# A layer front interleaved with attention tiles: the recurrence placed beside the coupling network, and the last output projection in another bank

### Which function is being tuned?

```python
# front: s = attn(xn), g = silu(ffn(xn)), x = x + s * g
h = _ln(x, ln1_w, ln1_b)
xxx = h + (h - x_shifted) * ts
k, v, r = xxx @ Wk.T, xxx @ Wv.T, sigmoid(xxx @ Wr.T)
x = x + r * _wkv(time_first, k, v)            # the recurrence, a scan over 1024 tokens
h2 = _ln(x, ln2_w, ln2_b)
...
gf = _global_net(mean of xn over the tokens)  # three small products
out = xn
for _ in range(3):                            # three cycles
    tf = _coupling_net(out, w1, b1, w2, b2, w3, b3, w4, b4)   # gelu, gelu, gelu, sigmoid
    coupling = 0.1 + adaptive_range * (0.7 * gf + 0.3 * tf - 0.5) * 2.0
    out = out + coupling * _twist(out)
# then one attention over 1024 tokens, gated by two layers of windowed attention (8 heads) with MLP
for l in range(2):
    o = local_attention(q, k, v)
    x = x + o @ wo
    ...                                       # layer norm, MLP
```

### What does the change do?

The front's products for k, v and r are made right after the normalised input, and the recurrence's steps on DVE and ACT are given places 11 to 35, where the first two cycles of the network now have 20 to 39. So the network's cycles 0 and 1 write to other buffers (parts of `ff`) instead of `k_c`, `v_c`, `aa` and `e_a`, which the recurrence holds. The third cycle follows the second at once, and the rest of the front comes 11 places earlier. The two halves of the front exchange their PSUM banks (`6 + c` becomes `7 - c` throughout). In the layers, the last tile's output projection goes to bank 3 instead of bank 4, and no longer waits for the addition of the tile before it.

```diff
+        cn_bufs = (ff[:, 0, :], ff[:, 1, 0:HALF], ff[:, 1, HALF:T], ff[:, 2, :])
+
+        def cn_buffers(cy):
+
+            return cn_bufs if cy < 2 else (k_c, v_c, aa, e_a)
...
-        WKV0 = 37
-        CYCLE_AT, SECOND, OUT0 = (17, 27, WKV0 + 14), WKV0 + 24, WKV0 + 47
+        CYCLE_AT, SECOND, OUT0 = (20, 30, 40), 50, 73
...
 # TensorE, block0
+                for c in range(2):
+                    yield from place.until(10 + c)
+                    pe.wait_ge(xn_c.sem, xn_c.at(b, c + 1))
+                    pe.wait_ge(mixed.sem, mixed.at(b, c + 1))
+                    product(w("wk"), z_c, c).then_inc(k_ps.sem, 1)
...
+                yield from place.until(13)
+                pe.wait_ge(k_sb.sem, k_sb.at(b, 2))
+                mm(ps[:, 6, :], w("wv"), z_c[:, cols(0)], start=True, stop=True).then_inc(v_ps.sem, 1)
...
-                yield from network((0, 1))
-                for c in range(2):
-                    yield from place.until(WKV0 + c)
-                    pe.wait_ge(cycle[c].sem, cycle[c].at(b, 6))
-                    product(w("wk"), z_c, c).then_inc(k_ps.sem, 1)
...
-                yield from network((2,))
+                yield from network(range(CYCLES))
...
 # TensorE, layers
-                    if i:
+                    if 0 < i < NT - 1:
                         pe.wait_ge(y_tile.sem, y_tile.at(li, i))
                     for hp in range(PAIRS):
-                        last = mm(ps[:, 4, 0:P], wo[:, hp, :], o_ring[:, i % 2, hp, :], start=(hp == 0), stop=(hp == PAIRS - 1))
+                        last = mm(ps[:, 3 if i == NT - 1 else 4, 0:P], wo[:, hp, :], o_ring[:, i % 2, hp, :], start=(hp == 0), stop=(hp == PAIRS - 1))
...
 # ScalarE, block0: second_exps() and gates() hold the recurrence's later functions
+                    for c in range(2):
+                        yield from place.until(at + 3 + c)
+                        if cy == 0 and c:
+                            second_exps()
...
 # VectorE, block0
+                for at, c in ((13, 0), (15, 1)):
+                    yield from place.until(at)
+                    recurrence_top(c)
...
+                for at, step_of, c in ((18, recurrence_sum, 0), (19, recurrence_sum, 1), (22, recurrence_parts, 0), (23, recurrence_parts, 1),
+                                       (25, recurrence_values, 0), (26, recurrence_values, 1)):
+                    yield from place.until(at)
+                    step_of(c)
+                yield from network(0)
+                for at, c in ((32, 0), (34, 1)):
+                    yield from place.until(at)
+                    recurrence_out(c)
+                yield from network(1)
+                yield from network(2)
```

More of the change, by code:

```diff
@@ L391, in turn4 @@
                 for i in range(4):
-                    last = nc.tensor.transpose(ps[:, 6 + c, i * P:(i + 1) * P], tiles(4 * c + i), ident)
+                    last = nc.tensor.transpose(ps[:, 7 - c, i * P:(i + 1) * P], tiles(4 * c + i), ident)
                 return last
@@ L415, in block0 @@
                 mm(ps[:, 7, 1:2], w("gc2", 64), g1[0:64, :], start=True, stop=True).then_inc(gc_ps.sem, 1)
+                yield from place.until(15)
+                pe.wait_ge(v_sb.sem, v_sb.at(b, 1))
+                product(w("wv"), z_c, 1).then_inc(v_ps.sem, 1)
                 yield from place.until(16)
@@ L418, in block0 @@
                 mm(ps[:, 7, 2:3], w("gc3", 32), g2[0:32, :], start=True, stop=True).then_inc(gc_ps.sem, 1)
+                yield from place.until(17)
+                pe.wait_ge(v_sb.sem, v_sb.at(b, 2))
+                product(w("wr"), z_c, 1).then_inc(r_ps.sem, 1)
+                yield from place.until(18)
+                pe.wait_ge(gc_sb.sem, gc_sb.at(b, 3))
+                product(w("wr"), z_c, 0).then_inc(r_ps.sem, 1)
                 def network(cycles):
                     for cy in cycles:
-                        at = CYCLE_AT[cy]
+                        at, (k_n, v_n, a_n, _) = CYCLE_AT[cy], cn_buffers(cy)
                         for c in range(2):
@@ L439, in network @@
                                 lo = c * HALF + q * 256
-                                last = mm(ps[q * 64:(q + 1) * 64, 6 + c, 0:256], w("cn2"), k_c[:, lo:lo + 256], start=True, stop=True)
+                                last = mm(ps[q * 64:(q + 1) * 64, 7 - c, 0:256], w("cn2"), k_n[:, lo:lo + 256], start=True, stop=True)
                             last.then_inc(cn_ps.sem, 1)
@@ L454, in network @@
                             for h in range(2):
-                                last = mm(ps[:, 6 + c, h * 256:(h + 1) * 256], cn4_half[rows, h, :], aa[rows, 0:256], start=True, stop=True)
+                                last = mm(ps[:, 7 - c, h * 256:(h + 1) * 256], cn4_half[rows, h, :], a_n[rows, 0:256], start=True, stop=True)
                             last.then_inc(cn_ps.sem, 1)
@@ L502, in block0 @@
                         pe.wait_ge(kc_sq.sem, kc_sq.at(b, 2 * j + c + 1))
-                        last = mm(ps[:, 6 + c, :], w("wcv")[:, j * P:(j + 1) * P], relus[j][:, cols(c)], start=(j == 0), stop=(j == 3))
+                        last = mm(ps[:, 7 - c, :], w("wcv")[:, j * P:(j + 1) * P], relus[j][:, cols(c)], start=(j == 0), stop=(j == 3))
                     last.then_inc(vv_ps.sem, 1)
@@ L525, in block0 @@
                     for i in range(4):
-                        last = mm(ps[:, 6 + c, i * P:(i + 1) * P], xn1[:, (4 * c + i) * P:(4 * c + i + 1) * P], w("av"), start=True, stop=True)
+                        last = mm(ps[:, 7 - c, i * P:(i + 1) * P], xn1[:, (4 * c + i) * P:(4 * c + i + 1) * P], w("av"), start=True, stop=True)
                     last.then_inc(va_ps.sem, 1)
@@ L819, in block0 @@
                 fn(g1[0:64, :], ps[0:64, 7, 0:1], ACT.Gelu, bias=v("gc_b1", 64), scale=1.0 / T).then_inc(gc_sb.sem, 1)
+                yield from place.until(14)
+                act.wait_ge(v_ps.sem, v_ps.at(b, 1))
+                fn(v_c[:, cols(0)], ps[:, 6, :], ACT.Copy).then_inc(v_sb.sem, 1)
                 yield from place.until(15)
@@ L822, in block0 @@
                 fn(g2[0:32, :], ps[0:32, 7, 1:2], ACT.Gelu, bias=v("gc_b2", 32)).then_inc(gc_sb.sem, 1)
+                yield from place.until(16)
+                act.wait_ge(v_ps.sem, v_ps.at(b, 2))
+                fn(v_c[:, cols(1)], ps[:, 6, :], ACT.Copy).then_inc(v_sb.sem, 1)
+                for c in range(2):
+                    act.wait_ge(wkv[c].sem, wkv[c].at(b, 3))
+                    fn(e_a[:, cols(c)], e_a[:, cols(c)], ACT.Exp).then_inc(wkv_exp.sem, 1)
+                    fn(e_b[:, cols(c)], e_b[:, cols(c)], ACT.Exp).then_inc(wkv_exp.sem, 1)
                 yield from place.until(17)
@@ L825, in block0 @@
                 fn(tg[:, :], ps[:, 7, 2:3], ACT.Tanh, bias=dv("half_gc_b3"), scale=0.5).then_inc(gc_sb.sem, 1)
[L826 to L849, removed]
@@ L850, in block0 @@
-                yield from network((0, 1))
-                for c in range(2):
[L852 to L865, removed]
-                for c in range(2):
-                    yield from place.until(WKV0 + 7 + c)
+                for n, c in enumerate((1, 0)):
+                    yield from place.until(18 + n)
+                    act.wait_ge(r_ps.sem, r_ps.at(b, n + 1))
+                    fn(r_c[:, cols(c)], ps[:, 7 - c, :], ACT.Tanh, scale=0.5).then_inc(r_sb.sem, 1)
@@ L868, in block0 @@
+                yield from place.until(20)
+                for c in range(2):
                     tables(ACT.Ln)
@@ L871, in block0 @@
                     fn(h_pad[:, cols(c, 1)], e_a[:, cols(c)], ACT.Ln).then_inc(wkv_ln.sem, 1)
-                for c in range(2):
-                    yield from place.until(WKV0 + 9 + c)
-                    act.wait_ge(wkv[c].sem, wkv[c].at(b, 8))
-                    fn(e_a[:, cols(c)], e_a[:, cols(c)], ACT.Exp).then_inc(wkv_exp2.sem, 1)
-                    fn(e_b[:, cols(c)], e_b[:, cols(c)], ACT.Exp).then_inc(wkv_exp2.sem, 1)
-                for c in range(2):
-                    fn(z_c[:, cols(c)], z_c[:, cols(c)], ACT.Tanh, bias=dv("half_u"), scale=0.5).then_inc(wkv_gate.sem, 1)
@@ L879, in block0, with second_exps, gates @@
-                yield from network((2,))
+                def second_exps():
+                    for c in range(2):
+                        act.wait_ge(wkv[c].sem, wkv[c].at(b, 8))
+                        fn(e_a[:, cols(c)], e_a[:, cols(c)], ACT.Exp).then_inc(wkv_exp2.sem, 1)
+                        fn(e_b[:, cols(c)], e_b[:, cols(c)], ACT.Exp).then_inc(wkv_exp2.sem, 1)
+                def gates():
+                    for c in range(2):
+                        fn(z_c[:, cols(c)], z_c[:, cols(c)], ACT.Tanh, bias=dv("half_u"), scale=0.5).then_inc(wkv_gate.sem, 1)
@@ new lines, in network @@
+                def network(cy):
+                    at, (k_n, v_n, a_n, e_n) = CYCLE_AT[cy], cn_buffers(cy)
+                    for c in range(2):
+                        yield from place.until(at + 1 + c)
```

(98 more changed lines are left out.)

51 lines of the change are left out of this document (21 added, 30 removed).

### Where does the old version spend its time?

The page is one execution under the profiler, slowest core; times in us unless marked ns, Lnnn a source line. Parts: engine busy times, 40 slices in busy tenths (PEclk is TensorE's granted clock), DMA queues, the critical chain, the costliest instruction groups (busy, mean ns, idle before and its releaser), DMA issues.

```text
span 3127.2 us, 44946 instructions
## 1 busy us (share of the span) xinstructions
PE 2449.9 (78%) x16656; PEld 1461.4 (47%) x16656; DVE 1975.8 (63%) x3475; ACT 1760.5 (56%) x2969; POOL 862.6 (28%) x452
## 2 busy tenths in 40 slices
PE   4588787886878868887788777887788887878877
PEld 2255354553545535455354443544445444454544
DVE  5546676576755767467674676736767377772755
ACT  4446556465555645566455665646655475553644
POOL 0114151141502315033150322404233041420532
PEclk9799898998989989998899988999888998889989
DMA  2001000110001001000010100001010010100110
GB/s 71 0 25 29 14 21 13 35 26 18 19 11 39 23 18 30 18 22 23 21 26 18 25 23 21 23 18 25 22 25 20 18 28 19 25 19 21 33 28 16
DMA packets 49467, 72.69 MB, mean 23 GB/s; under 512 B 6480, under 2 KB 23248, under 8 KB 48976
## 3 DMA queue, kind: packets, MB, share of 16 engines
q1 hardware_dynamic: 49232, 69.57, 8.7%
HBM read 33.90 MB, written 4.19 MB: 12 GB/s over the span
## 4 chain that ended last, share of the span: by engine, by line
PE 45%; DVE 20%; issue 17%; ACT 12%; POOL 4%; SPq 0%; DVEq 0%; DMA 0%; ACTq 0%; POOLq 0%
PE ps L547 6%; PE ps L399 5%; PE ps L668 4%; PE ps L559 3%; PE ps L630 3%; PE ps L675 3%; ACT big L783 3%; PE ps L642 3%; PE ps L620 2%; PE ps L585 2%; PE ps L586 2%; ACT L783 2%; POOL work L1545 2%; DVE den L1405 2%; PE ps L503 2%
## 5 line engine op out<-in xcount | busy, mean ns | idle before, releaser
L783 ACT ACTIVATE big<-ps 128x512 f32<-128x512 f32 x896 | 495.2, 596 | 491.5 <-PE ps L585 163.0
L1549 POOL TENSOR_TENSOR work<-work,big 128x1024 f32<-128x1024 f32 x128 | 303.8, 2374 | 1436.2 <-DVE big L1385 1426.6
L1545 POOL TENSOR_TENSOR work<-work,rden 128x1024 f32<-128x1024 f32 x128 | 245.7, 1920 | 665.2 <-DVE rden L1407 665.2
L1390 DVE TENSOR_REDUCE ssq<-big 128x16 f32<-128x1024 f32 x128 | 155.1, 1212 | 159.2 <-ACT big L783 158.8
L1553 POOL TENSOR_TENSOR work<-work,rn 128x1024 f32<-128x1024 f32 x128 | 249.4, 1948 | 10.0
L642 PE MATMUL ps<-ff,layer_w 128*128 128x128 f32 x1024 | 167.5, 315 | 78.4 <-DVE y L1412 62.3
L668 PE MATMUL ps<-work,mlp_w 128*128 128x512 f32 (+1 forms) x384 | 205.3, 669 | 25.3 <-ACT work L783 24.6
L642 PEld LDWEIGHTS ps<-ff,layer_w 128*128 128x128 f32 x1024 | 153.9, 224 | 119.3 <-issue 110.6
L1405 DVE TENSOR_REDUCE den<-work 128x8 f32<-128x1024 f32 x128 | 155.8, 1217 | 83.2 <-ACT work L783 82.9
L783 ACT ACT_TABLE_LOAD x158 | 202.7, 1283 | 2.8
L630 PEld LDWEIGHTS ps<-big,v_shift 128*64 128x64 f32 x2048 | 143.1, 147 | 110.4 <-issue 109.5
(11 more groups left out here) (214 smaller groups left out, 5352.1 us busy)
## 6 DMA issues: line engine op xcount, KB each, us to landing
v_shift<-v_win SPq DMA_DIRECT2D x240, 128.0 KB, 2.3
layer_w<-in_layers SPq DMA_DIRECT2D x64, 256.0 KB, 3.3
mlp_w<-in_mlps SPq DMA_DIRECT2D x16, 533.0 KB, 3.7
x_in<-in_x SPq DMA_DIRECT2D x8, 512.0 KB, 4.7
out<-work SPq DMA_DIRECT2D x8, 512.0 KB, 3.7
big<-in_table SPq DMA_DIRECT2D x1, 2048.0 KB, 9.9
front_w<-in_front SPq DMA_DIRECT2D x1, 1408.0 KB, 5.6
work<-in_mask SPq DMA_DIRECT2D x1, 256.0 KB, 4.0
```

Source lines behind the costliest of these rows:

```text
L783: return nc.scalar.activation(out, in_, func, **more)
L1545: add(p, p, each(rden[:, i % 2, :], P), ALU.mult).then_inc(p_norm.sem, 1)
L1549: add(rot[:, i % 2, :], rot[:, i % 2, :], rot_sin, ALU.add).then_inc(rot_sum.sem, 1)
```

### How long did it take before?

| what | value |
|---|---|
| time, median of 3 runs (range) | 3129.37 us (3128.78 to 3129.74) |
| the profiled execution's own time | 3128.99 us |
| its span | 3127.2 us |
| busy: PE, DVE, ACT, POOL | 2449.9, 1975.8, 1760.5, 862.6 us |
| table loads of ACT | 158, 1283 ns each |
| the chain of waits, by engine | PE 45%, DVE 20%, issue 17%, ACT 12%, POOL 4% |
| tiles of layer 0 with a front beside them: from the first to the eighth rotation on POOL | 595.07 to 686.05 us |
| the same without a front (last batch) | 2888.04 to 2953.88 us |

### What happened to the run time?

New time over old: 1.0215, so slower.

The changed kernel takes 3196.04 us (median of four runs, 3193.78 to 3198.05) against 3129.51 us before (3128.78 to 3129.74): the ratio is 1.0215, 95% interval 1.0201 to 1.0229. It is 66.5 us slower.

The account below looks back on a forecast made before the run. It took three engines coupled in order as the limit: 15 us at the opening, 40 in seven passes and 15 from the last projection sum to 70, taken as 60 because of waits: 3069 us, between 3025 and 3115.

Parts of the forecast that it names:

- The opening: Before the first batch: the recurrence's 24 us mostly disappear into idle time of three network cycles, about 15 us less, once.
- The end and tail of layer 0, which lose the recurrence: From layer 0's eighth tile to layer 1: network cycle and second normalisation replace the recurrence, 76.27 us becomes about 65.
- The tiles that receive it: Six tiles that receive the recurrence can take it only partly, VectorE busy 33.11 of 51 us: 12 us charged.
- Layer 1 and what follows: Layer 1 starts without the third cycle's end and second normalisation's start, tail free of filler: about 7 us less a pass.
- The last projection: Last projection of each layer: done earlier in its own bank, about 1 us in each of 16 layers, 15 us.
- The other side: Recurrence steps ahead of maxima lengthen six tiles by 4 us instead of 2, layer 1 gains nothing: 3190 us; slower 0.08.

Follow-up runs that it names:

- its base: Kernel before with only the last projection's other bank, GpSimd's operations cut to an eighth of their columns and preceded by 3 to 10 single-column operations: 2978.63 us.

### Why was the prediction wrong?

The forecast was 3069 us, 60 us faster; measured were 3196.04 us, 66.5 us slower. The main cause is contention between VectorE and GpSimd, to which the forecast gave no price. The change puts the recurrence's steps, and later steps of the front, into stretches in which GpSimd multiplies the tiles, and there operations that read two inputs in SBUF, and some with one, wait for GpSimd's operations or make them wait: VectorE is busy 2080.0 instead of 1975.8 us on the same instructions. Set against a kernel that has only the last projection's part, the rest of the change ("the move") costs 117.6 us; with GpSimd's operations cut to an eighth of their columns in both kernels it gains 8.6 us, and with GpSimd kept about as slow but moving hardly any data it gains 26.7 us.

Point by point, with the times of a pass on the mean of the seven that carry a front:

- **The opening.** Forecast: the recurrence disappears into idle time of the network's cycles, 15 us less. The first tile started 9.6 us earlier. Right in kind, and 5 us too large.
- **The end and tail of layer 0, which lose the recurrence.** Forecast: from 76.3 to 65 us; measured 64.2 us. The mechanism is right, the closeness in part luck: 1.4 us of it is the last projection's other bank, and about 4 us the clock's. The stretch ran at a mean granted clock of 0.97, and in another kernel, which differs in GpSimd's operations, it took 63.91 us in a pass at 0.97 and 68.00 us in one at 0.89, with the other engines busy equally long.
- **The tiles that receive it.** This step failed. The forecast charged 12 us a pass over six tiles, since VectorE had room there (33.11 us busy of 51). Measured were 22.8 us against the kernel before, and 22.9 against the kernel with the last projection's part alone. The load by itself is rightly sized by the 12: with GpSimd cut in both kernels the same tiles grow by 10.6 us. What was put at nothing is that steps beside GpSimd take longer. With GpSimd idle a subtraction takes 0.69 us and a scan 1.23 us, and in the tiles they took up to 2.65 and 3.25 us. The warning stood in the trace before. One step of the network took 1.98 us beside a GpSimd operation that had started 0.66 us earlier, and the same step for the other half of the tokens took 0.54 us with GpSimd idle:

```profile
640.92 2.35 POOL L1549 TENSOR_TENSOR work<-work,big 128x1024 f32<-128x1024 f32 x1 [1.54 <-DVE big L1385]
641.58 1.98 DVE L1199 TENSOR_SCALAR e_a<-e_a,derived_vec,c 128x512 f32<-128x512 f32 x1 [0.73 <-ACT e_a L783]
645.87 0.54 DVE L1199 TENSOR_SCALAR e_a<-e_a,derived_vec,c 128x512 f32<-128x512 f32 x1
```

- **Layer 1 and what follows.** This step failed too, by more, and for the same reason. Forecast: about 7 us less a pass, as the front is finished earlier. Measured from before to after: tiles 5.0 us more, rest 3.4 us less. Part of that is the last projection's; the move alone costs 6.4 us in the tiles and 0.4 us in the rest, 13.8 us a pass away from the forecast, where layer 0's tiles are 10.9 us away. The front's range reduction and normalisation came out of the tail, where GpSimd is idle, into the tiles: the normalisation's step went from a mean of 343 to 751 ns. With GpSimd cut, the move makes both stretches shorter, by 3.1 and 1.6 us, near what was forecast.
- **The last projection.** Forecast 15 us; alone it gained 49.6 us, three times as much. Its mechanism was right and the size was off: the additions were counted as 1 us a layer because VectorE keeps its order, but the queue in front of the seventh addition was the long part (13 us of the front's range reduction), and the last projection and the first MLP products no longer come behind it.
- **The other side.** The forecast's way to a slower kernel was that recurrence steps queued ahead of a tile's maxima make six tiles longer by 4 us each, with nothing gained in layer 1; it ended at 3190 us. Its sizes are nearly what came. Queuing as such is not the cause: with GpSimd cut the same steps stand in the same queues, and the move costs nothing. Putting three of the steps behind the maxima took 52 us off VectorE's busy time and made layer 0's tiles 4.6 us a pass shorter, but the whole kernel only 9.4 us faster.

Open remains what sets the granted clock in these kernels. With the three steps behind the maxima the end and tail of layer 0 ran at 0.90 instead of 0.97 and took 3.8 us a pass longer, which gave back 27 of the 32 us that the tiles had gained. And in layer 0's tiles the move lowered the clock from 0.90 to 0.87, so some of its cost there is TensorE's slower running, at most 7.4 of the 22.9 us by TensorE's busy time.

### What carries over to other kernels?

Before work is moved in under another stage, ask what VectorE's instructions will stand beside, not only how full VectorE is: an operation with two SBUF inputs, or a `TENSOR_SCALAR` like those stretched here, is worth its undisturbed length only where GpSimd rests. Two checks are cheap: compare the longest with the shortest of one form of instruction, and compare an engine's busy time before and after when its instruction count is the same. Compare all passes of a loop, not one: here the pass shown of one run had gained 0.9 us and the mean of seven 4.6 us. And change two things in two steps: here one part of the change was worth 49.6 us and the other hid it.

### What did the runs show of the hardware?

- VectorE and GpSimd take turns by whole instructions. A 128x512 subtraction with both inputs in SBUF took 0.69 us alone and 2.65 us behind a GpSimd operation of 128x1024, and that operation grew from 2.35 to 3.22 us behind a scan. The Trainium skill's "GPSIMD Engine Reference", section "Key points", names VectorE operations in a two-port mode or with two SBUF inputs as those that contend. The trace agrees for the second kind: a 128x1024 subtraction with one of its two inputs in PSUM took 1224 to 1226 ns each time, with GpSimd at work or not.
- Some operations with one tensor in SBUF as their input were stretched as well: a 128x512 `TENSOR_SCALAR` of the front took 0.43 us with GpSimd idle and up to 2.45 us beside it.
- Reductions with their one input in SBUF were not stretched: one over 1024 columns keeps 1209 ns in the changed kernel (1212 before), while in 75 of its 128 executions GpSimd works beside it for at least 0.6 us.
- GpSimd operations on one column each let VectorE through: between such operations subtractions kept 0.69 us, while a run of ten on GpSimd grew from 1.47 to 3.30 us. The whole price fell on GpSimd, and hardly any of it on the time: 2951.93 us for the changed kernel and 2978.63 us for its base, against 2967.35 and 2975.99 us without these operations.
- In the kernel before, 129 us of VectorE's 1975.8 us were gone with GpSimd's work cut to an eighth, and the whole kernel was 128 us faster (3128.11 to 3000.40 us).
- The end and tail of a layer took 63.91 us in a pass at a mean granted TensorE clock of 0.97 and 68.00 us in a pass of the same execution at 0.89, with the same instructions and the other three engines busy equally long.
